# Two of eight heads on GpSimd from the fifth tile of layer 1, with VectorE's masks read from PSUM as early

## What was changed

GpSimd makes two heads of each tile, 3 and 7, and does so from tile 4 on. Its two max instructions come first and the two multiplies behind them, and TensorE waits for GpSimd's head of the group of four that it is about to use. VectorE's masks are in PSUM from tile 4 on too, in banks 5 and 7. The scores of the later half (c from 4 to 7) therefore leave bank 7 for bank 6, which the transposes use, and the last transposes wait for the scores before them to be copied out. In `wrap_up` tiles ScalarE makes the next mask before the pieces of `wrap_up` and not behind them.

```diff
-    POOL_FROM = 12
+    POOL_FROM = 4
+    POOL_HEADS = (3, 7)
     MASK_BANK = (5, 7)
+    SCORE_BANK = (7, 7, 7, 7, 6, 6, 6, 6)
...
         def by_pool(num):
 
-            return (H - 1,) if num >= POOL_FROM else ()
+            return POOL_HEADS if num >= POOL_FROM else ()
...
+        def pool_turn(num, Q):
+
+            return pool_made(num - 1) + sum(h // 4 <= Q for h in by_pool(num))
...
                         for h in by_pool(num):
-                            own = T[place(num)][:, h, :]
                             pool.wait_ge(r_ready, g * H + h + 1)
                             if used_by(num) >= 0:
                                 pool.wait_ge(pe_quad, used_by(num) * NQ + h // 4 + 1)
-                            nc.gpsimd.tensor_scalar(own, R[g % 2][:, h, :], 1.0, th[:, jt, S * H + h:S * H + h + 1],
-                                                    ALU.min, ALU.max).then_inc(p_max, 1)
+                            nc.gpsimd.tensor_scalar(T[place(num)][:, h, :], R[g % 2][:, h, :], 1.0,
+                                                    th[:, jt, S * H + h:S * H + h + 1], ALU.min, ALU.max)\
+                                .then_inc(p_max, 1)
+                        for h in by_pool(num):
+                            own = T[place(num)][:, h, :]
                             pool.wait_ge(mask_sb, num - POOL_FROM + 1)
-                            pool.wait_ge(p_max, pool_made(num))
+                            pool.wait_ge(p_max, pool_turn(num, h // 4))
                             nc.gpsimd.tensor_tensor(own, own, M[:, num % US, :], ALU.mult).then_inc(p_made, 1)
...
                     if num >= POOL_FROM:
                         if num >= POOL_FROM + 2:
                             act.wait_ge(t_made, (num - 1) * NQ)
+                        elif num == POOL_FROM:
+                            act.wait_ge(tab_in, 1)
                         else:
-                            act.wait_ge(t_sb, NI)
+                            act.wait_ge(rec_ready, NP)
+                            act.wait_ge(t_sb, 2 * (NP - 2))
...
+                        if POOL_FROM <= S * NT + jt + 1 < n * NT:
+                            mask((S * NT + jt + 1) // NT, (jt + 1) % NT)
                         if g == 0:
                             wrap_up(jt)
-                        if POOL_FROM <= S * NT + jt + 1 < n * NT:
-                            mask((S * NT + jt + 1) // NT, (jt + 1) % NT)
...
+                if q == NP - 1:
+                    pe.wait_ge(t_sb, 2 * (NP - 1))
...
             def scores(c, w):
                 for q in range(2):
-                    last = nc.tensor.matmul(ps[:, 7, 2 * q * KH:2 * (q + 1) * KH], hT[:, 2 * c + q, :],
+                    last = nc.tensor.matmul(ps[:, SCORE_BANK[c], 2 * q * KH:2 * (q + 1) * KH], hT[:, 2 * c + q, :],
...
                         if any(h // 4 == Q for h in by_pool(num)):
-                            pe.wait_ge(p_made, pool_made(num))
+                            pe.wait_ge(p_made, pool_turn(num, Q))
```

More of the change, by code:

```diff
@@ L583, in t_out @@
                 nc.scalar.activation(bt[:, c * IB:(c + 1) * IB, :],
-                                     ps[:, 7, 0:IB * KH].rearrange("p (t c) -> p t c", c=KH), ACT.Copy).then_inc(t_sb, 1)
+                                     ps[:, SCORE_BANK[c], 0:IB * KH].rearrange("p (t c) -> p t c", c=KH), ACT.Copy)\
+                    .then_inc(t_sb, 1)
             def own_out():
```

## What the kernel has to compute

```python
h = relu(layernorm(x))                       # x: 4096 x 64
x = x + layer0(h, adj, W, a)                 # one head: softmax over neighbours, elu
h = relu(layernorm(x))
x = x + layer1(h, adj, ...)                  # below

def layer1(atom_embeddings, edges, Qw, Qb, Kw, Kb, Vw, Vb, a, Pw, Pb):
    Q, K, V = atom_embeddings @ Qw + Qb, atom_embeddings @ Kw + Kb, atom_embeddings @ Vw + Vb
    A1, A2 = a[:, :D, :], a[:, D:, :]        # 8 classes, D = 512, 8 heads
    S1 = jnp.einsum('id,kdh->ikh', Q, A1)
    S2 = jnp.einsum('jd,kdh->jkh', K, A2)
    kidx = jnp.clip(edges, 0, nb - 1)
    e = S1[rows[:, None], kidx] + S2[rows[None, :], kidx]
    valid = (edges >= 0)[..., None]
    e = jnp.where(valid, jax.nn.leaky_relu(e, negative_slope=0.2), 0.0)
    attn = jax.nn.softmax(e, axis=1)         # over the 4096 columns, for each head
    out = jnp.einsum('ijh,jhd->ihd', attn, V.reshape(n, 8, 64)).reshape(n, 512)
    return out @ Pw + Pb
```

## Baseline

| what | value |
|---|---|
| time, median of 3 (lowest to highest) | 600.1 us (599.93 to 600.27) |
| the profiled execution | 600.57 us, span of its slowest core 598.6 us |
| spans of the 8 cores | 593.9 to 598.6 us |
| TensorE / VectorE / ScalarE / GpSimd busy | 95% / 90% / 78% / 17% |
| `T` of a head on VectorE (L1103), mask in SBUF or PSUM | 740 ns each, overlapping; five take 3.39 us |
| `T` of a head on GpSimd, max (L395) and multiply (L399) | 0.69 us as a rule, and 1166 ns in the mean |
| mask into PSUM (L692) / into SBUF (L697) on ScalarE | 692 / 706 ns |
| `Ws` of a tile on ScalarE (L712, 8 heads) | 2.0 us |
| value matmuls of a tile (L1665, 32) / weight matmuls (L1677, 16) | 3.62 / 1.90 us, the next one starts 3.43 / 1.72 us later |

### Its profile

How to read it: one execution, slowest core, us unless ns; L and a number is a source line. 1 busy time by engine, 2 the same in 40 slices (tenths; PEclk the granted TensorE clock), 3 DMA queues, 4 the chain that set the end, 5 groups by cost and what they waited for, 6 DMA issues and landing times.

```text
span 598.3 us, 12959 instructions; the slowest of 8 cores (593.9 to 598.6 us)
## 1 busy us (share of the span) xinstructions
PE 567.5 (95%) x5049; PEld 187.1 (31%) x5049; DVE 538.1 (90%) x820; ACT 465.6 (78%) x1021; POOL 100.8 (17%) x110
## 2 busy tenths in 40 slices
PE   4599999989999998989998999999999999999997
PEld 3334433223333332222222223333222233232224
DVE  7799896999999999999998899695899998989937
ACT  3789978977887669757779985985988879898813
POOL 0000000000000000000432433232434323333400
PEclk9899999999999998999999999999999999999999
DMA  8899999999999944000003000000000000000000
GB/s 241 290 345 341 346 335 345 344 323 345 341 338 342 337 173 141 2 1 2 2 1 141 2 2 1 2 1 2 2 1 1 2 1 2 2 1 2 2 2 12
DMA packets 11301, 76.48 MB, mean 128 GB/s; under 512 B 2073, under 2 KB 2073, under 8 KB 2658
## 3 DMA queue, kind: packets, MB, share of 16 engines
q1 hardware_dynamic: 11234, 75.59, 37.3%
HBM read 75.31 MB, written 0.28 MB: 126 GB/s over the span
## 4 chain that ended last, share of the span: by engine, by line
PE 44%; DMA 21%; ACT 16%; DVE 11%; issue 7%; ACTq 0%; DVEq 0%; SPq 0%
PE ps L1665 27%; DMA raw<-in_adj 19%; PE ps L1677 13%; ACT pos L416 6%; DVE T L1103 4%; ACT Ws L712 3%; DVE T0s L1103 2%; DVE T L962 2%; PE ps L1715 1%; DMA R<-row_scores 1%; ACT R L673 1%; ACT M L697 1%; ACT bt L509 1%; ACT Mt L684 1%; DMA x_h<-in_x 1%
## 5 line engine op out<-in xcount | busy, mean ns | idle before, releaser
L962 DVE SCALAR_TENSOR_TENSOR T<-r,th,pos 128x1024 f32<-128x1024 f32 x128 | 158.3, 1278 | 11.4 <-ACT pos L416 7.0
L416 ACT ACTIVATE pos<-raw 128x2048 bf16<-128x2048 int32 x64 | 121.3, 1906 | 33.2 <-DMA raw<-in_adj 33.1
L1103 DVE SCALAR_TENSOR_TENSOR T<-R,th,ps 128x512 f32<-128x512 f32 x182 | 121.6, 740 | 13.4 <-ACT ps L692 13.2
L712 ACT ACTIVATE Ws<-h,bt 128x64 f32<-128x64 f32 x512 | 128.8, 337 | 4.3 <-PE ps L1677 3.7
L1460 PE MATMUL ps<-T,wh 128*32 128x512 f32 x1024 | 119.9, 601 | 5.5 <-DVE T L962 5.5
L1665 PE MATMUL ps<-T,Ws 128*32 128x512 f32 x1088 | 122.9, 592 | 0.0
L395 POOL TENSOR_SCALAR T0s<-R,th 128x512 f32<-128x512 f32 x13 | 11.7, 898 | 334.0 <-PE ps L1665 290.8
L1665 PE MATMUL ps<-T0s,Ws 128*32 128x512 f32 x544 | 63.6, 607 | 4.5 <-ACT Ws L712 2.0
L1469 PE MATMUL ps<-T,d0e 128*32 128x512 f32 x512 | 64.4, 603 | 2.0 <-DVE T L962 2.0
L1103 DVE SCALAR_TENSOR_TENSOR T0s<-R,th,ps 128x512 f32<-128x512 f32 x91 | 62.2, 740 | 4.3 <-issue 2.0
L1677 PE MATMUL ps<-T,dz 128*2 128x512 f32 x544 | 63.5, 592 | 1.8 <-issue 1.8
(11 more groups left out here) (238 smaller groups left out, 488.6 us busy)
## 6 DMA issues: line engine op xcount, KB each, us to landing
raw<-in_adj SPq DMA_DIRECT2D x64, 1024.0 KB, 19.2
R<-row_scores SPq DMA_DIRECT2D x3, 2048.0 KB, 8.8
x_h<-in_x SPq DMA_DIRECT2D x2, 512.0 KB, 5.1
A0s<-in_qkv SPq DMA_DIRECT2D x1, 390.0 KB
bt<-in_a SPq DMA_DIRECT2D x1, 256.0 KB
row_scores<-A0s SPq DMA_DIRECT2D x1, 144.0 KB
bt<-in_Pw SPq DMA_DIRECT2D x1, 128.0 KB
out<-res SPq DMA_DIRECT2D x1, 128.0 KB, 2.2
```

The lines of the kernel that those rows point to most:

```text
L416: nc.scalar.activation(pos[:, u // 2 % PN, :, u % 2 * CH:(u % 2 + 1) * CH], raw[:, u % RS, :, :], ACT.Relu)\
L712: w = nc.scalar.activation(Ws[:, u, h, :], h0[:, jt, :], ACT.Copy, scale=dd[:, jt, S * H + h:S * H + h + 1])
L962: nc.vector.scalar_tensor_tensor(out=T0[:, num % TS, :], in0=r0[:, p % 2, :], scalar=th0[:, jt:jt + 1], in1=pos[:, (p * NG1 + jt // UJ) % ...
L1103: p = nc.vector.scalar_tensor_tensor(out=T[u][:, h, :], in0=R[g % 2][:, h, :], scalar=th[:, jt, S * H + h:S * H + h + 1], in1=M[:, num % U ...
```

## A guess before measuring

TensorE was taken to bound layer 1. The best sum, 1.8 + 1.7 - 0.4 = 3.1 us, less 0.8 us for collisions, gave 600.1 - 2.3 = 597.8 us, range 595.8 to 600.3.

## Measured

Slower: a run takes 0.52% more time than it did.

The changed kernel is slower: the ratio to the kernel before is 1.0052 (95% interval 1.0033 to 1.0072), on 600.27 us some 3.1 us. The profiled execution took 602.83 us, the span of its slowest core was 601.0 us. Three of its five runs, 628.5 to 629.2 us, were disturbed, with cores of one die at a mean clock of 0.94, and are left out; the two that count took 602.83 and 604.55 us.

What follows compares the result with a forecast made beforehand.

Steps and rivals of the forecast that it cites:

- GpSimd's collisions: Tiles 6 and 7: about a dozen small VectorE steps on two SBUF operands collide with GpSimd; 0.8 us taken off.
- The collisions in tiles 6 and 7: The dozen small VectorE steps there, with GpSimd busy 3.7 us of each tile; 0.8 us taken off the gain.
- The wait at tile 5: TensorE's 1.61 us wait for VectorE's last head goes, as tiles 4 and 5 free 2.6 us of VectorE.
- ScalarE's squares: After tiles 4 and 5, VectorE will stop for them until about 263.7 us, but TensorE has its tile.
- the 1.8 us that the forecast counted for tiles 5 and 7: Gain from TensorE's waits of 1.61 and 0.19 us at tiles 5 and 7, where VectorE's last head is late.
- The wait for the evacuation at tile 16: TensorE's 1.67 us stop at tile 16 goes, as ScalarE reaches the evacuation early enough; 1.7 us gained.
- ScalarE's tables come 2 us earlier: Ahead of tile 16's evacuation: tables start once VectorE has made bmn, some 2 us earlier.
- The wait at tile 19: TensorE's 0.89 us wait for ScalarE's weights stays in part; stages 17 to 19 follow the evacuation by a fixed time.
- past tile 12 VectorE already idles, so that buys nothing: From tile 12, one head less on VectorE, 0.66 us, gains nothing because VectorE already idles there.
- The 0.4 us that the sum took off: Subtracted in the best sum, 1.8 + 1.7 - 0.4 = 3.1 us; no place in the kernel is named.

## Looking back

### Why the prediction was wrong

The forecast was 597.8 us, faster by 2.3 us; the kernel became 3.1 us slower. A stop is a time in which TensorE, which bounds this part of the kernel, has nothing to do.

- **The main cause: GpSimd, given work from tile 4 on, starts it while VectorE is still making tiles 2 and 3 with the mask in SBUF, and each holds the other up.** VectorE's tile 3 went from 7.3 to 12.1 us, TensorE stopped for 6.04 us inside tile 3 and ran for some 4 us behind it at 1.2 GHz in place of 2.4 (granted clock 0.50 until 259 us, 1.00 from 260), which cost 1.95 us more. Between the slowest cores of the two executions 8.1 us were lost there, and 5.4 to 7.8 us core by core. With one wait that keeps GpSimd out until VectorE has ended tile 3, the kernel took 594.5 to 595.5 us, 0.9911 of the time before; with eight such GpSimd instructions added to the kernel before and nothing else, it took 607.5 us against 600.2.
- **The step that failed** is the one on GpSimd's collisions. It looked for them among VectorE's small steps in tiles 6 and 7, because those are tiles that GpSimd now works for, and took 0.8 us off for them. It didn't ask when GpSimd would start: its wait is for a free buffer, which comes two tiles ahead of VectorE's need. At that time VectorE's large instructions, and not only its small steps, read two operands from SBUF. For this collision it took off nothing, and it cost some 8 us. The trace before had a clue, one of GpSimd's max instructions that ran against VectorE's SBUF masks and took 3.43 us in place of 0.69:

```profile
292.70 3.43 POOL L395 TENSOR_SCALAR T0s<-R,th 128x512 f32<-128x512 f32 x1 [291.23 <-PE ps L1665]
```

```profile
287.53 8.04 DVE L1103 SCALAR_TENSOR_TENSOR T<-R,th,M 128x512 f32<-128x512 f32 x12
```

It shows only GpSimd's side: VectorE's twelve instructions kept their 0.66 us apiece. VectorE's own side showed in a small step with two SBUF operands, which took 1.14 us in place of 0.16.

- **The collisions in tiles 6 and 7 exist and were sized too small**, at 0.8 us. TensorE's stop at tile 7 grew from 0.19 to 1.58 us. In the kernel with the one wait more, where tile 3 is undisturbed, six of VectorE's small steps in tiles 6 and 7 took 3.2 us longer together, against 2.6 us freed by the heads, and TensorE stopped for 0.66 us at tile 6 and 1.52 us at tile 7. With GpSimd left out of tiles 4 to 11 it stopped for 1.24 us at tile 5 and 0.53 us at tile 7.
- **The wait at tile 5 went, as forecast** (1.61 us before, none after), and VectorE did stop for ScalarE's squares (a step of the layer norm), for 3.83 us. But the 1.8 us that the forecast counted for tiles 5 and 7 did not come even without the collision in tile 3: with the one wait more the slowest core's TensorE stopped for 2.2 us at tiles 6 and 7 in place of 1.8 us at 5 and 7. That term of the sum failed as well.
- **The wait for the evacuation at tile 16 went, as forecast**, which brought TensorE 1.84 us. The way there was another. The forecast had ScalarE's tables come 2 us earlier, but they started 12.0 us ahead of TensorE's values of tile 15 before the change and 11.9 us ahead of them after. What moved is the next mask, of 2.1 us, which ScalarE made before the tables and not behind them; so the evacuation began 2.2 us behind the start of those values (329.83 and 327.65 us) in place of 4.1 us (325.61 and 321.53 us). ScalarE in the changed kernel, tables and evacuation:

```profile
315.78 0.60 ACT L665 ACTIVATE th<-bt 128x256 f32<-128x256 f32 x2
...
329.83 1.06 ACT L739 ACTIVATE accS<-ps 128x512 f32<-128x512 f32 x2
```

The second head alone does not do it: with that part of the change and nothing else the stop was still 1.49 us.

- **The wait at tile 19 was put down to the wrong engine.** The profile names the features that ScalarE scales (`Ws`) as its releaser, and the forecast kept a part of the wait for that reason. In the trace before, VectorE ended that tile's last head at 340.69 us and TensorE went on at 340.79. With a head less on VectorE from tile 12 on, and nothing else changed, this wait and the like one at tile 35 (0.31 + 0.94 us before), which the forecast didn't count, were gone, and the ratio was 0.9955. So "past tile 12 VectorE already idles, so that buys nothing" was wrong too: it idles in most tiles, but not in those behind a segment's start, where it made three tiles in a row without a break (from 331.38 us on).
- Without the collision in tile 3 the forecast would have been too cautious: the change with the one wait more won some 5 us where 2.3 were forecast. Its sum would not have been right for all that. The stops that went are those at tiles 16, 19 and 35, 3.8 us together; nothing came at tiles 5 to 7, and where the rest of the 5 us lies is not shown. The 0.4 us that the sum took off has no row behind it.

On the collision, the Trainium skill says in SBUF — State Buffer, section "SBUF: two separate sides", that VectorE and GpSimd share one pair of ports, held as an exclusive lock for a whole instruction by whichever starts first, and that a VectorE instruction contends for it in a 2-port mode, or with two SBUF inputs while GpSimd reads SBUF. The traces agree where they can be read: the 1.75 us of a VectorE instruction with two SBUF inputs, in the kernel before with eight GpSimd instructions added, is its own 0.68 and about one GpSimd multiply (1.17 us alone), and with an input in PSUM it stays at 0.68 us.

### What to carry to other kernels

When work moves to GpSimd, look at the time at which its waits let it begin, and not at the tile that it is for, and see what VectorE executes then: if that reads two operands from SBUF, both can slow down, here VectorE by 4.8 us in one tile. Keep GpSimd back by one semaphore until VectorE's operands are in PSUM. A stop of TensorE can cost more than its length: on the eight cores the stops of 4.4 to 6.5 us cost 1.3 to 2.8 us more through the clock, while behind stops of up to 1.7 us it was at 1.00 and they cost nothing more. And before a wait is put down to the releaser that the profile names, check which engine ended its work for that tile just ahead of it.

### What the runs showed of the hardware that was not expected

In tile 3 the slowdown is mutual: two of GpSimd's max instructions took 3.60 us against VectorE's SBUF masks and 1.35 us against its PSUM masks, and seven of VectorE's eleven instructions of 0.7 us grew to 1.1 to 1.7 us. Against a run of VectorE instructions without other steps in between it was GpSimd alone that waited: in the kernel before one max took 3.43 us, and with two heads from tile 12 on two of them took 7.02 us, while VectorE kept 0.66 us for each of 12 and 13 instructions. Instructions of VectorE with a single SBUF input can be caught as well: in the changed kernel a copy of 16x128 took 0.99 us while GpSimd multiplied, and 0.21 us before the change.

```profile
305.85 0.99 DVE L1232 COPY bmrep<-bm 16x128 f32<-16x128 f32 x1
```

```profile
301.25 0.21 DVE L1220 COPY bmrep<-bm 16x128 f32<-16x128 f32 x1
```

The first is of the changed kernel and the second of the kernel before, both from VectorE's timeline. TensorE's clock was at 1.00 in all stretches shown in which it had no stop, and at 0.66 to 0.82 in the mean around the stops of 4.9 and 6.0 us, with 0.50 and 1.00 as its two levels; the Trainium skill, in TensorE: Matmul & The Clock Gate, section "What's actually happening", calls 1.2 GHz the state of an idle engine and 2.4 GHz that of a busy one, and these rows agree.
